# A graph network on Trainium2: the root products of a layer move from one stage to the next

**Profiler page.** One profiled execution on the slowest core, in us unless ns is written; L12 is line 12 of the kernel. 1 busy time (PEld: TensorE's weight loads), 2 busy tenths in 40 slices (PEclk: granted clock), 3 DMA queues, 4 the chain that ended last, 5 costly groups with the idle time before them and its releaser, 6 DMA issues. The chain is left out here.

```text
span 5644.0 us, 104606 instructions
## 1 busy us (share of the span) xinstructions
PE 4248.0 (75%) x20702; PEld 3012.5 (53%) x20703; DVE 3464.8 (61%) x11450; ACT 2394.0 (42%) x5908; POOL 3489.3 (62%) x3294
## 2 busy tenths in 40 slices
PE   1899488777777436666599999995566688888887
PEld 0888455444545225555466777764455444444444
DVE  3999257676776268787623333335666567777776
ACT  0999345555555234444333333321221143444433
POOL 2777588756788826346552223446557677777776
PEclk9999798787877558888899999997667799999998
DMA  3999446655555335555454444435666344444445
GB/s 66 313 328 331 138 105 154 146 134 137 141 134 129 83 92 160 143 156 146 133 136 122 128 123 126 129 104 123 132 128 129 76 115 122 122 118 116 118 111 102
DMA packets 949405, 783.04 MB, mean 139 GB/s; under 512 B 86768, under 2 KB 805645, under 8 KB 948974
## 3 DMA queue, kind: packets, MB, share of 16 engines
q1 hardware_dynamic: 795038, 568.31, 35.3%
q0 software_dynamic: 139104, 197.12, 16.4%
q10 hardware_dynamic: 14832, 13.51, 1.2%
HBM read 430.30 MB, written 359.82 MB: 140 GB/s over the span
## 5 line engine op out<-in xcount | busy, mean ns | idle before, releaser
L875 PE MATMUL relate_pm<-relate_mk,const_Wrel 128*128 128x512 f32 x1616 | 757.4, 624 | 80.3 <-DVE relate_mk L781 80.3
L1400 POOL DMA_INDIRECT norm_ring<-t_h,const_gidx x391 | 386.2, 988 | 628.9 <-PE norm_sums L1471 466.9
L1581 POOL DMA_INDIRECT attend_ring<-t_nodeq,const_qidx x392 | 626.8, 1599 | 119.5 <-issue 119.2
L1400 POOL DMA_INDIRECT weigh_ring<-t_h,const_gidx x391 | 383.2, 980 | 385.1 <-PE weigh_sums L1471 171.7
L738 POOL DMA_INDIRECT relate_got<-t_state,relate_gi x416 | 478.3, 1150 | 146.5 <-issue 123.7
L1400 POOL DMA_INDIRECT close_ring<-t_mix,const_gidx x391 | 398.8, 1020 | 267.3 <-issue 105.8
L875 PEld LDWEIGHTS relate_pm<-relate_mk,const_Wrel 128*128 128x128 f32 x1616 | 316.8, 202 | 451.7 <-issue 300.2
L1565 POOL DMA_INDIRECT attend_ring<-t_node,const_gidx x392 | 403.4, 1029 | 235.9 <-issue 112.2
L781 DVE SCALAR_TENSOR_TENSOR relate_mk<-relate_marks,relate_ehT 128x512 f32<-128x512 uint8 x808 | 500.4, 687 | 61.1 <-ACT relate_ehT L838 42.5
L750 POOL DMA_INDIRECT t_sums<-relate_row,relate_si x392 | 437.8, 1117 | 123.1 <-issue 118.6
L1471 PE MATMUL close_sums<-close_ring,close_pick 128*128 x1568 | 314.5, 382 | 165.9 <-DVE close_pick L1431 118.8
(11 more groups left out here) (297 smaller groups left out, 10013.4 us busy)
## 6 DMA issues: line engine op xcount, KB each, us to landing
t_node<-enter_hp SPq DMA_DIRECT2D x97, 512.0 KB
t_state<-close_xo SPq DMA_DIRECT2D x97, 260.0 KB
relate_x<-t_state SPq DMA_DIRECT2D x97, 260.0 KB
t_sums<-const_zeros SPq DMA_DIRECT2D x97, 258.0 KB
relate_ag<-t_sums SPq DMA_DIRECT2D x97, 258.0 KB
enter_x<-in_x_dram SPq DMA_DIRECT2D x97, 256.0 KB
t_xb<-enter_xb SPq DMA_DIRECT2D x97, 256.0 KB, 3.4
t_nodeq<-enter_hq SPq DMA_DIRECT2D x97, 256.0 KB
```

Of the source, the lines that this page charges most:

```text
L875: te.matmul(self.pm[g.half % len(self.pm)][:, :], self.c["Wrel"][:, r, :], self.mk[:, r % self.MK], start=r == 0, stop=r == self.R - 1).th ...
L1400: pl.indirect_dma_start(out=self.ring[:, (t % RING) * D:(t % RING + 1) * D], out_offset=None, in_=self.table[:, :], in_offset=bass.Indirec ...
L1581: pl.indirect_dma_start(out=self.ring[:, (t % RING) * 2 * D + D:(t % RING + 1) * 2 * D], out_offset=None, in_=self.side_table[:, :], in_of ...
```

**Starting point.**

- time, median of 3: 5637.46 us (5637.37 to 5644.8)
- profiled execution, its own time: 5645.72 us
- its span: 5644.0 us
- TensorE (PE) busy in the span: 4248.0 us (75%)
- VectorE (DVE) busy: 3464.8 us (61%)
- ScalarE (ACT) busy: 2394.0 us (42%)
- GpSimd (POOL) busy: 3489.3 us (62%)
- moved by DMA: 783.04 MB
- norm, from the trace: about 2796 to 3834 us
- close, from the trace: about 3834 to 4466 us

**Reference program.**

```python
def _sage_conv(x, src, dst, Wl, Wr, b):
    n = x.shape[0]
    msg_sum = jax.ops.segment_sum(x[src], dst, num_segments=n)
    deg = jax.ops.segment_sum(jnp.ones_like(dst, dtype=x.dtype), dst, num_segments=n)
    agg = msg_sum / jnp.maximum(deg, 1.0)[:, None]
    return agg @ Wl + x @ Wr + b
...
h = _sage_conv(x, src, dst, W1l, W1r, b1)
h = (h - bn_mean) * jax.lax.rsqrt(bn_var + BN_EPS) * bn_gamma + bn_beta
h = jax.nn.relu(h)
out = _sage_conv(h, src, dst, W2l, W2r, b2)
...
h = jnp.maximum(_layernorm(x, axis=-1), 0.0)
x = x + _L2_gnn_ref(h, edge_index, ...)
```

**Modification.** Norm now multiplies `fT` only by the left half of `W2` (128 columns) into two alternating PSUM banks, adds b2 alone to x for `part`, and stores `fT` itself to a new DRAM table `ft` of 512 KB a block; `fT` has four buffers instead of two. Close loads `fT` back, multiplies it by the right half of `W2` behind the sums of each block, and VectorE adds in two steps: the means to `part`, then the products. Close's TensorE also loads its next list of places apart from its loop over the sums (`tensor_start` with its default). The unroll of attend's TensorE program goes from 10 to 8.

```diff
--- before.py
+++ after.py
@@ -1965,7 +1965,7 @@
                     for q in range(Q):
                         last = te.transpose(pgt[:, q * P:(q + 1) * P], gT[:, q * P:(q + 1) * P], c["ident"][:, :])
                     last.then_inc(gt_done, 1)
-            laps(te, body, DEPTH, 10)
+            laps(te, body, DEPTH, 8)
 
 
 def weigh_layer(nc, a, c, s):
@@ -2086,6 +2086,13 @@
             laps(te, body, DEPTH, 4)
 
 
+def hidden(table, g):
+
+
+    first = g.n * -2 * P + (NG - 1) * 2 * P
+    return table[bass.ds(first, 2 * P), :].rearrange("(k p) j -> p k j", p=P)
+
+
 def sage_layer(nc, a, c, s):
 
 
@@ -2096,15 +2103,16 @@
         ag = ph.sb("ag", [P, 2, Q, D])
         agT = ph.sb("agT", [P, 2, Q * P])
         hT = ph.sb("hT", [P, 2, Q * P])
-        fT = ph.sb("fT", [P, 2, 2, Q * P])
+        fT = ph.sb("fT", [P, 4, 2, Q * P])
         mix = ph.sb("mix", [P, 4, Q, D])
         pT = ph.ps("pT")
         pf = ph.ps("pf")
-        po = ph.ps("po", (P, 2 * GROUP))
+        po = [ph.ps(f"po{k}") for k in range(2)]
         h_loaded = Stream(ph, "h_loaded", 4)
         x_loaded = Stream(ph, "x_loaded", 8)
         mix_stored = Stream(ph, "mix_stored", 4)
         part_stored = Stream(ph, "part_stored", 8)
+        ft_stored = ph.sems("ft_stored", 4)
         names = ("ht", "hT", "agt", "agT", "pre", "f", "prod", "mix", "part")
         ht_done, hT_done, agt_done, agT_done, pre_done, f_done, prod_done, mix_done, part_done = (
             ph.sem(n + "_done") for n in names)
@@ -2122,14 +2130,19 @@
                     h_loaded.load(sp, h, s["h2"], g)
                     part_stored.drained(sp, g)
                     x_loaded.load(sp, x, s["x2"], g)
+                if g := t.at(3):
+                    sp.wait_ge(f_done, g.n * 2 + 2)
+                    sp.dma_start(hidden(s["ft"], g), fT[:, g.slot(4)]).then_inc(ft_stored[g.slot(4)], 16)
                 if g := t.at(6):
+                    done(sp, part_done, g)
+                    part_stored.store(sp, s["part"], x, g)
                     done(sp, mix_done, g)
                     mix_stored.store(sp, s["mix"], mix, g)
-                    done(sp, part_done, g)
-                    part_stored.store(sp, s["part"], x, g)
             laps(sp, body, DEPTH, 8)
             mix_stored.end(sp)
             part_stored.end(sp)
+            for k in range(4):
+                sp.wait_ge(ft_stored[k], 16 * len(range(k, NG, 4)))
 
         @block.gpsimd
         def _(pl):
@@ -2151,20 +2164,16 @@
                 if g := t.at(4):
                     k = g.slot(8)
                     x_loaded.landed(dve, g)
-                    dve.tensor_tensor(x[:, k], x[:, k], over_q(c["b2"], P), ALU.add)
-                    dve.drain()
-                    done(dve, prod_done, g)
-                    dve.tensor_tensor(x[:, k], q4(po[:, :], 2 * D)[:, :, D:2 * D], x[:, k],
-                                      ALU.add).then_inc(part_done, 1)
+                    dve.tensor_tensor(x[:, k], x[:, k], over_q(c["b2"], P), ALU.add).then_inc(part_done, 1)
             laps(dve, body, DEPTH, 8)
 
         @block.scalar
         def _(act):
             def body(t):
                 if g := t.at(4):
-                    done(act, part_done, g)
+                    done(act, prod_done, g)
                     mix_stored.drained(act, g)
-                    act.activation(mix[:, g.slot(4)], q4(po[:, :], 2 * D)[:, :, 0:D], ACT.Copy).then_inc(mix_done, 1)
+                    act.activation(mix[:, g.slot(4)], q4(po[g.slot(2)][:, :]), ACT.Copy).then_inc(mix_done, 1)
                 if g := t.at(1):
                     done(act, ht_done, g)
                     ahead(act, pre_done, Block(g.n * 2 + 1, 0, 0), 4)
@@ -2177,8 +2186,9 @@
                     for k in range(2):
                         act.wait_ge(pre_done, g.n * 2 + (k + 1))
                         if k == 0:
-                            ahead(act, prod_done, g, 2)
-                        act.activation(fT[:, g.slot(2), k], pf[:, :], ACT.Relu,
+                            ahead(act, prod_done, g, 4)
+                            g.emptied(act, ft_stored)
+                        act.activation(fT[:, g.slot(4), k], pf[:, :], ACT.Relu,
                                        bias=c["bns"][:, 2 + k:3 + k], scale=c["bns"][:, k:k + 1]).then_inc(f_done, 1)
             laps(act, body, DEPTH, 8)
 
@@ -2209,12 +2219,11 @@
                     prepare(g)
                 if g := t.at(3):
                     te.wait_ge(f_done, g.n * 2 + 2)
-                    ahead(te, mix_done, g, 1)
-                    ahead(te, part_done, g, 1)
+                    ahead(te, mix_done, g, 2)
                     for q in range(Q):
                         for k in range(2):
-                            last = te.matmul(po[:, q * 2 * D:(q + 1) * 2 * D], fT[:, g.slot(2), k, q * P:(q + 1) * P],
-                                             c["W2"][:, k, :], start=k == 0, stop=k == 1)
+                            last = te.matmul(po[g.slot(2)][:, q * P:(q + 1) * P], fT[:, g.slot(4), k, q * P:(q + 1) * P],
+                                             c["W2"][:, k, 0:D], start=k == 0, stop=k == 1)
                     last.then_inc(prod_done, 1)
                 if g := t.at(1):
                     done(te, m.agg_moved, g)
@@ -2235,7 +2244,11 @@
         sums = ph.sb("bn", [P, Q, 6])
         mv = ph.sb("mv", [P, 4, Q, 2])
         ve, half, root = (ph.sb(n, [P, 4 * Q]) for n in ("ve", "half", "root"))
+        fT = ph.sb("fT", [P, 4, 2, Q * P])
+        pr = [ph.ps(f"pr{k}") for k in range(2)]
         loaded = Stream(ph, "loaded", 4)
+        ft_loaded = ph.sems("ft_loaded", 4)
+        prod_done = ph.sem("prod_done")
         xo_stored = Stream(ph, "xo_stored", 8)
         x_done, stat_done, nb_done = (ph.sem(n + "_done") for n in ("x", "stat", "nb"))
         blanked = ph.sem("blanked")
@@ -2250,6 +2263,8 @@
                 if g := t.at(0):
                     ahead(sp, x_done, g, 4)
                     loaded.load(sp, x, s["part"], g)
+                    ahead(sp, prod_done, g, 4)
+                    sp.dma_start(fT[:, g.slot(4)], hidden(s["ft"], g)).then_inc(ft_loaded[g.slot(4)], 16)
                 for g in t.four(1, 2):
                     sp.wait_ge(nb_done, g.turn(4) + 1)
                     xo_stored.store(sp, s["state0"], xo, g, XW)
@@ -2273,7 +2288,10 @@
                     loaded.landed(dve, g)
                     done(dve, m.agg_moved, g)
                     xo_stored.drained(dve, g)
-                    dve.tensor_tensor(xo[:, k, :, 0:D], ag[:, g.slot(2)], x[:, g.slot(4)], ALU.add).then_inc(x_done, 1)
+                    dve.tensor_tensor(x[:, g.slot(4)], ag[:, g.slot(2)], x[:, g.slot(4)], ALU.add)
+                    dve.drain()
+                    done(dve, prod_done, g)
+                    dve.tensor_tensor(xo[:, k, :, 0:D], q4(pr[g.slot(2)][:, :]), x[:, g.slot(4)], ALU.add).then_inc(x_done, 1)
                     dve.drain()
                     row_statistics(dve, xo, k, sums, mv).then_inc(stat_done, 1)
                 if groups := t.four(0, 1):
@@ -2295,11 +2313,18 @@
 
         @block.tensor
         def _(te):
-            until, prepare = m.tensor_start(te, apart=False)
+            until, prepare = m.tensor_start(te)
 
             def body(t):
                 if g := t.at(0):
                     m.tensor_block(te, until, g)
+                    g.filled(te, ft_loaded)
+                    ahead(te, x_done, g, 2)
+                    for q in range(Q):
+                        for k in range(2):
+                            last = te.matmul(pr[g.slot(2)][:, q * P:(q + 1) * P], fT[:, g.slot(4), k, q * P:(q + 1) * P],
+                                             c["W2"][:, k, D:2 * D], start=k == 0, stop=k == 1)
+                    last.then_inc(prod_done, 1)
                     prepare(g)
             laps(te, body, DEPTH, 11)
 
@@ -2373,7 +2398,7 @@
 
     s = {"out": out}
     for name, rows, w in (("node0", N, 2 * D), ("nodeq", N, D), ("sums", N, AW), ("state0", N, XW),
-                          ("xb", N, D), ("h1", N, D), ("r1", N, D), ("h2", N, D), ("x2", N, D), ("mix", N, D), ("part", N, D),
+                          ("xb", N, D), ("h1", N, D), ("r1", N, D), ("h2", N, D), ("x2", N, D), ("mix", N, D), ("part", N, D), ("ft", NG * 2 * P, GROUP),
                           ("dtab", ET, P), ("wtab", ET, P)):
         s[name] = nc.dram_tensor(f"t_{name}", (rows, w), F32).ap()
     s["rtab"] = nc.dram_tensor("t_rtab", (4, STEP_COLUMNS * P), I32).ap()
```

**Predicted.** The prediction took TensorE to bound norm, and three engines to come close to close's period without much exceeding it. From 5637 us it took 150 off norm and added 55 in close: about 5540 us, range 5475 to 5615.

**After the run.** Change in run time: -1.2%.

| | before | after |
|---|---|---|
| time, median of 4 | 5641.13 us (5637.37 to 5650.15) | 5578.44 us (5564.2 to 5584.1) |
| profiled execution: span | 5644.0 us | 5582.2 us |
| TensorE busy in the span | 4248.0 us | 4201.6 us |
| VectorE busy | 3464.8 us | 3460.2 us |
| moved by DMA | 783.04 MB | 885.82 MB |

The ratio of after to before is 0.9883, 95% interval 0.9859 to 0.9906: 63 us, 1.2% faster.

A forecast was written before the change was run, and what follows sets the result against it.

The forecast's parts named there:

- The prediction gave 164: Norm: halving the second products' width takes 1.67 us from each of 98 blocks, 164 us of TensorE; 150 us taken off norm.
- The new store of 512 KB a block is off the path: Norm: the store costs about 1.9 us of DMA a block, and 6.7 us still fit in a period of 8.9.
- I take 7.0 us a block, 55 us more: Close: TensorE, VectorE and DMA come close to the present 6.45 us a block, so it grows to 7.0, 55 us more.
- The clearing product ahead of which TensorE idles on its own issue stays: Close: TensorE's idling on its own issue ahead of the clearing product remains after the change; no separate size given.
- I expect its clock to rise and the sums to shorten: Close: a busier TensorE is granted more than 0.67, as weigh had 0.85 at 63% busy, which shortens the sums.
- The way to slower that the prediction named: Close: clock stays near 0.67, 8.4 us a block, close grows 190 us against norm's 150 gained: 5677 us; slower had chance 0.12.

**Why the prediction was right, and where its steps missed.**

The prediction was 5540 us (5475 to 5615), the measured time 5578.4, against 5641.1 before. Direction and range held; the forecast gain of 97 us was 63. Three steps missed, and the 140 us wide range covers them.

**The main cause of the gain is less TensorE work in the stage that TensorE bounds.** TensorE was busy for 1001 of norm's 1038 us, and the change halved the width of the second products there: their busy time went from 356.0 to 198.1 us, and to 192.4 with the new store left out. Without the store norm took 882.6 us instead of 1038.2, 155.6 less; the second output bank and the four buffers are part of that, but TensorE's idle time did not fall (37 us before, 44 then), so the gain is the width's. The prediction gave 164 by comparing two groups of 16 instructions and took 150 with waits. That step was right.

**"The new store of 512 KB a block is off the path": wrong.** It was argued from the DMA engines' share, of which enough was free (0.68 after). But the store of the hidden activations costs norm 34 us beside narrow products (916.7 with it, 882.6 without) and 40 us beside wide ones (1078.1 against 1038.2). About half of it is idle time of TensorE and half longer busy time, and no wait of TensorE in norm ends with a DMA; the mechanism stays open. This is why norm gained 121.5 and not 155.6.

**"I take 7.0 us a block, 55 us more" in close: near the measured 67.9, for the wrong reason, so that it came near is luck.** The step took the growth from three engines that come close to their limits, with TensorE at 5.7 to 6.9 us a block. TensorE was busy for 4.9 of 7.05 us a block (485 / 98), and the largest term is a wait for a load, not an engine at its limit. Four differences make up the growth instead. They are taken along a row of kernels, 622.8 to 607.5 to 599.2 to 622.3 to 690.7 us, so that they add up to 67.9 by construction, each from single profiled executions:

- TensorE waits for the load of the activations, and this alone costs 68 to 69 us of close, 56 to 60 by the medians of the kernels' times. With the load in place but not waited for, close took 621.8 us instead of 690.7, at a DMA share of 0.82; with no load and no store of them at all, 622.3. The load is late by its place in the program: SyncE waits once in four blocks for VectorE's scales before it issues four stores, and the loads of the next blocks stand behind. With the stores two blocks later and nothing else changed, the wait went from 47.8 us to none, close to 622.6, and the kernel to 5522.4 us.
- The change also lets TensorE load its next list of places outside its loop over the sums, and this gives 15 us back: alone in the old close it brought it from 622.8 to 607.5 at a clock of 0.67.
- The products themselves, 204 us of work, cost nothing: with them on a fixed tile besides, close took 599.2 at a clock of 0.95. The 8 us less are as much as unedited stages scatter.
- VectorE's second addition, with the waits that couple it to TensorE, goes with 23 us: 622.3 with them and 599.2 without, no load waited for in either. The addition itself is 66 us of work. Taken out of the changed kernel it left the total unchanged within its spread (5576.0 against 5578.4), since VectorE then waited for the late products.

**"The clearing product ahead of which TensorE idles on its own issue stays": wrong.** That idle time, 65.5 us in close before, was 6.3 after the change and none with the places loaded outside the loop in the old close. This is where the 15 us come from; the rest of the 65.5 came back as idle time ahead of the sums.

**"I expect its clock to rise and the sums to shorten": right.** The granted clock of close went from 0.68 to 0.89, the sums from 314.5 to 230.3 us. With the stores moved, so that no load is late, it was 0.94. In the changed kernel, after a wait of 3.28 us for the load, a block's products ran at 0.50 and took 3.78 us instead of 2.05.

**The way to slower that the prediction named**, 5677 us with the clock of close staying near 0.67, did not come: the clock rose, and with the products on a fixed tile and the places loaded outside the loop the old kernel even became 0.45% faster.

**What to carry to other kernels.**

Before work is moved onto data that must be loaded, read the program of the queue that will load it: a load that stands behind a store, and the store behind a wait for a slow group step, comes late and in bursts, though the mean share of the DMA engines was only 0.73 here. It cost close 68 of the 122 us won in norm, and moving four stores by two blocks took 56 us off the kernel's time (5578.4 to 5522.4). A stage in which TensorE was idle for 40% of the time could take 204 us of work almost for free, as its clock rose from 0.67 to 0.95; where TensorE had 96% of a stage, even a background store cost 40 us, so measure it first.

**What the runs showed of the hardware that was not expected.**

- 204 us of TensorE work added to a stage of 607.5 us left it no longer (599.2), as the granted clock rose from 0.67 to 0.95 and the stage's own sums went from 315.1 to 214.1 us.
- DMA engines at 0.82 of their time and 208 GB/s did not slow close's gathers or loads enough to cost anything (621.8 us, against 622.3 at 0.58 and 126 GB/s).
- A store of 512 KB a block out of SBUF slowed norm's TensorE by 0.35 to 0.41 us a block (34.1 / 98 and 39.9 / 98), with the DMA share at 0.57 to 0.68, about half of it as longer busy time. No run here tells how.
- After a wait of 3.28 us for a load TensorE's next 16 products ran at half its clock (3.78 us instead of 2.05); after one of 3.45 us for a pick the next 16 instructions took the usual 2.05.
